# Routing from raw rows with centred weights, values factored out of the attention, attention in and behind the expert loop

**Profile.** One profiled execution on the slowest core, in us unless ns is written; L12 is line 12 of the kernel. 1 busy time (PEld: TensorE's weight loads), 2 busy tenths in 40 slices (PEclk: granted clock), 3 DMA queues, 4 the chain that ended last, 5 costly groups with the idle time before them and its releaser, 6 DMA issues.

```text
span 184.4 us, 3859 instructions
## 1 busy us (share of the span) xinstructions
PE 153.1 (83%) x1223; PEld 142.1 (77%) x1223; DVE 114.4 (62%) x321; ACT 90.4 (49%) x138; POOL 105.4 (57%) x106
## 2 busy tenths in 40 slices
PE   0999499959999987899999999999999999970000
PEld 0459168949899987799999999999999999960000
DVE  0995986996955654556566566556566655635261
ACT  2056588462778563366566556556555654100000
POOL 0145255654302788787777777787777787244050
PEclk9999958996999999999999999999999999998555
DMA  6729989001000011011111111111121132100994
GB/s 173 231 61 282 426 377 437 14 2 46 14 14 14 20 43 41 28 57 44 54 41 43 52 36 43 53 40 43 43 52 43 43 49 35 35 0 0 252 304 127
DMA packets 13930, 17.11 MB, mean 93 GB/s; under 512 B 1760, under 2 KB 12389, under 8 KB 13666
## 3 DMA queue, kind: packets, MB, share of 16 engines
q1 hardware_dynamic: 7586, 10.03, 15.6%
q0 software_dynamic: 2496, 4.66, 9.8%
q10 hardware_dynamic: 3840, 2.32, 4.4%
HBM read 12.81 MB, written 4.65 MB: 95 GB/s over the span
## 4 chain that ended last, share of the span: by engine, by line
PE 67%; DVE 11%; DMA 8%; POOL 6%; issue 4%; ACT 1%; SPq 0%; POOLq 0%
PE bank L1047 16%; PE bank L1039 16%; PE bank L1059 16%; PE bank L898 4%; DMA XN<-expert_rows 3%; PE bank L1021 3%; POOL X L528 3%; POOL expert_rows L520 2%; PE bank L1030 2%; PE bank L913 2%; DMA X<-x 2%; PE bank L904 2%; POOL XG L512 2%; PE bank L984 2%; PE bank L924 2%
## 5 line engine op out<-in xcount | busy, mean ns | idle before, releaser
L520 POOL DMA_INDIRECT expert_rows<-Y,IDX x39 | 42.7, 1095 | 22.2 <-issue 13.4
L419 ACT COPY GU<-Wgu 128x1024 f32 x39 | 40.8, 1046 | 20.7 <-PE bank L1047 20.7
L512 POOL DMA_INDIRECT XG<-xn_rows,IDX x39 | 38.2, 980 | 20.3 <-PE bank L1030 10.0
L1059 PE MATMUL bank<-DN,HG 128*128 128x128 f32 x312 | 41.4, 275 | 1.1 <-DVE Y L832 1.1
L1039 PE MATMUL bank<-XGT,GU 128*128 128x128 f32 x312 | 41.2, 275 | 0.0
L1047 PE MATMUL bank<-XGT,GU 128*128 128x128 f32 x312 | 41.2, 275 | 0.0
L1059 PEld LDWEIGHTS bank<-DN,HG 128*128 128x128 f32 x312 | 38.0, 192 | 1.4 <-DVE HG L821 0.7
L1047 PEld LDWEIGHTS bank<-XGT,GU 128*128 128x128 f32 x312 | 38.2, 193 | 0.0
L1039 PEld LDWEIGHTS bank<-XGT,GU 128*128 128x128 f32 x312 | 38.0, 192 | 0.0
L446 ACT ACTIVATE SG<-bank 128x512 f32<-128x512 f32 x39 | 23.3, 598 | 25.7 <-PE bank L1039 25.7
L821 DVE TENSOR_TENSOR HG<-SG,bank 128x512 f32<-128x512 f32 x39 | 26.8, 688 | 11.2 <-PE bank L1047 8.2
(11 more groups left out here) (131 smaller groups left out, 161.3 us busy)
## 6 DMA issues: line engine op xcount, KB each, us to landing
Wgu<-gate_up SPq DMA_DIRECT2D x1, 4096.0 KB, 12.4
Wd<-down SPq DMA_DIRECT2D x1, 2048.0 KB, 18.1
xn_rows<-XN SPq DMA_DIRECT2D x4, 256.0 KB
XN<-expert_rows SPq DMA_DIRECT2D x4, 256.0 KB, 5.3
XNT<-expert_rows ACTq DMA_DIRECT2D x4, 256.0 KB, 6.1
out<-X SPq DMA_DIRECT2D x3, 256.0 KB, 2.3
XG<-xn_rows,IDX POOLq DMA_INDIRECT x39, 2.5
expert_rows<-Y,IDX POOLq DMA_INDIRECT x39, 2.4
```

The costliest lines, as they stand in the source:

```text
L419: nc.scalar.copy(GU[:, r].rearrange("p k i -> p (k i)"), Wgu[:, bass.ds(e * (2 * I), 2 * I)]).then_inc(gate_up_placed, 1)
L512: nc.gpsimd.indirect_dma_start(XG[:, r], None, xn_rows, bass.IndirectOffsetOnAxis(IDX[:, s, 0:1], 0)).then_inc(gathered[r], 16)
L520: nc.gpsimd.indirect_dma_start(expert_rows, bass.IndirectOffsetOnAxis(IDX[:, s, 1:2], 0), Y[:, r], None, bounds_check=TOP * T, oob_is_err= ...
L1059: last = mm(bank[4][:, 0:D], HG[:, r, c * P:(c + 1) * P], DN[:, r, c * D:(c + 1) * D], start=(c == 0), stop=(c == IC - 1))
```

**Starting point.**

| what | value |
|---|---|
| median time of 3 runs | 186.69 us |
| time of the profiled execution | 186.31 us |
| span in the profile | 184.4 us |
| busy: PE, DVE, ACT, POOL | 153.1, 114.4, 90.4, 105.4 us |
| chain that ended last: PE, DVE, DMA, POOL | 67%, 11%, 8%, 6% |
| first gate product on the chain | at 51.43 us |
| last result of the loop (VectorE, L832) | from 166.32 us |
| granted PE clock 20 to 30 us, 40 to 50 us, 70 to 165 us | 0.66, 0.83, 1.00 |
| PE busy, 70 to 120 us | 48.56 of 50 us |
| DVE, ACT, POOL busy, 70 to 120 us | 30.26, 27.94, 38.46 us |

**Reference program.**

```python
xn = _layernorm(x, axis=-1)                       # x: 4 x 512 x 128, eps 1e-5
x = x + _L0_attn_ref(xn, w_qkv, w_out, b_out) + _L0_ffn_ref(xn, router_w, gate_w, up_w, down_w)

# attention: linear, 16 heads of 8
q, k = elu(q) + 1, elu(k) + 1
kv = einsum('bnhd,bnhm->bhdm', k, v)
z = 1.0 / (einsum('bnhd,bhd->bnh', q, k.sum(axis=1)) + 1e-06)
out = einsum('bnhd,bhdm,bnh->bnhm', q, kv, z).reshape(b, n, d) @ w_out.T + b_out

# experts: 8 of width 512, top 2
probs = softmax(xf @ router_w.T)
topk_p, topk_i = top_k(probs, 2); topk_p = topk_p / topk_p.sum(-1)
for e in experts:
    mask = (topk_i == e).any(-1)
    mean_w = (topk_p * (topk_i == e)).sum() / max(mask.sum(), 1)
    out = out + mask * ((silu(xf @ gw.T) * (xf @ uw.T)) @ dw.T) * mean_w
```

**Change tried.**

- Raw rows X are turned into XT. The router weights are centred (a product with a matrix that is 1/128 minus the identity, both signs negative), and logits are raw row times centred weight; no division by the deviation stands ahead of the choice of experts.
- Queries and keys come from XT and centred weights, tile by tile, scaled by the row's inverse deviation as ScalarE takes them out of PSUM. No values are made: the outer product of normalised rows and keys is summed over a batch, and multiplied with the value weights once for each batch.
- All 16 tiles are normalised on GpSimd, for the gather's source and for that outer product.
- Ranks are summed over tiles in PSUM by a product for each tile; several small operands of the choice lie in a PSUM bank.
- The expert weights are loaded at the start, on ScalarE's queue behind half of the rows.
- Rows lie 4 to a partition ("p c" in place of "c p"), so a partition's part of a batch is 2 KB in one piece.
- The loop over slots is written out, on all engines, with two pairs of PSUM banks. Between slots it holds the attention up to the first four of eight pairs of numerators; the other four, the turning and the projection follow behind the loop.

```diff
-        x_d = x.rearrange("(q c p) d -> q p c d", p=P, c=TPB)
+        x_d = x.rearrange("(q p c) d -> q p c d", p=P, c=TPB)
...
+ATTN_FROM, ATTN_EVERY = 3, 4
+NUM_FROM, NUM_EVERY = 18, 2
+BIAS_FROM = 26
...
         @block.sync
+            sp.dma_start(K[:, 0:NFIRST], const[:, 0:NFIRST]).then_inc(first_const_loaded, 16)
             for q in range(0, NBATCH, 2):
                 sp.dma_start(quarter(X, q), x_d[q]).then_inc(x_loaded[q], 16)
             sp.dma_start(Wqvkr[:], wqvkr).then_inc(attn_weights_loaded, 16)
+            sp.dma_start(K[:, NFIRST:NCONST], const[:, NFIRST:NCONST]).then_inc(const_loaded, 16)
...
-            sp.dma_start(Wgu[:], gate_up).then_inc(gate_up_loaded, 16)
-            sp.dma_start(Wd[:], down).then_inc(down_loaded, 16)
...
         @block.scalar
+            act.dma_start(Wr[:], wqvkr[:, 3 * D:3 * D + E]).then_inc(router_loaded, 16)
             for q in range(1, NBATCH, 2):
                 act.dma_start(quarter(X, q), x_d[q]).then_inc(x_loaded[q], 16)
+            act.dma_start(Wgu[:], gate_up).then_inc(gate_up_loaded, 16)
+            act.dma_start(Wd[:], down).then_inc(down_loaded, 16)
...
+            def take_pair(j):
+                act.wait_ge(qk_made, j + 1)
+                if j == 0:
+                    act.wait_ge(rs_ready, 1)
+                for c in range(2):
+                    t = 2 * j + c
+                    last = nc.scalar.activation(QKt[:, t], qk_bank(j)[:, c * 2 * D:(c + 1) * 2 * D], ACT.Identity,
+                                                scale=rs[:, t:t + 1])
+                last.then_inc(qk_taken, 1)
...
         @block.gpsimd
-            for t in range(NT - POOL_TILES, NT):
+            pool.wait_ge(rs_ready, 1)
+            for t in range(NT):
                 nc.gpsimd.tensor_scalar(XN[:, t], X[:, t], mv[:, t, 0:1], rs[:, t:t + 1],
-                                        ALU.subtract, ALU.mult).then_inc(xn_last_ready, 1)
+                                        ALU.subtract, ALU.mult).then_inc(xn_ready, 1)
...
         @block.vector, ahead of the loop
+            for t in range(NT):
+                if t % TPB == 0:
+                    dve.wait_ge(x_loaded[t // TPB], 16)
+                last = v.bn_stats(stats[:, t], X[:, t])
...
+            dve.wait_ge(logits_made, NBATCH)
+            step(v.tensor_reduce(top[:, 0], logits, AX_X, ALU.max))
+            step(v.tensor_tensor(Ls[:], logits, over_experts(top[:, 0]), ALU.subtract))
...
         @block.vector, in the loop
+            def cap(b):
+                dve.wait_ge(exp_terms, b + 1)
+                v.tensor_scalar(quarter(EX, b), quarter(EX, b), 1.0, None, ALU.min).then_inc(capped, 1)
+            def phi(b):
+                dve.wait_ge(capped, b + 1)
+                dve.wait_ge(qk_taken, 2 * b + 2)
+                v.scalar_tensor_tensor(quarter(EX, b), quarter(QKt, b), 1.0, quarter(EX, b), ALU.add,
+                                       ALU.max).then_inc(phi_ready, 1)
+            def key_sums(b):
+                dve.wait_ge(phi_ready, b + 1)
+                v.tensor_reduce(S4[:, b], quarter(EX, b)[:, :, D:2 * D].rearrange("p c d -> p d c"),
+                                AX_X, ALU.add).then_inc(key_sums_ready, 1)
...
         @block.tensor
+            def queries_and_keys(j):
+                if j >= 4:
+                    pe.wait_ge(qk_taken, j - 3)
+                for c in range(2):
+                    t = 2 * j + c
+                    ins = mm(qk_bank(j)[:, c * 2 * D:(c + 1) * 2 * D], XT[:, t * P:(t + 1) * P], WQKc[:],
+                             start=True, stop=True)
+                ins.then_inc(qk_made, 1)
...
+            def places(k):
+                first, last = k == 0, k == TOP - 1
+                flat = OH[:, k].rearrange("p t e -> p (t e)")
+                ins = mm(bank[0][:, P:P + NT * E], ones16[:], flat, start=first, stop=last)
+                if last:
+                    ins.then_inc(totals_made, 1)
+                mm(bank[1][:, 0:NT * E], upper16[:], flat, start=first, stop=False)
+                for t in range(NT - 1):
+                    after = NT - 1 - t
+                    ins = mm(ranks[:, t + 1:NT], ones16[:], OH[:, k, t].unsqueeze(1).to_broadcast([P, after, E]),
+                             start=False, stop=last and t == NT - 2)
...
+            def turn_queries(b):
+                for c in range(TPB):
+                    last = tp(bank[7][:, c * P:(c + 1) * P], EX[:, b * TPB + c, 0:D], ident)
+            def outer(b):
+                for c in range(TPB):
+                    last = mm(bank[2][:, 0:D], XN[:, b * TPB + c], EX[:, b * TPB + c, D:2 * D],
+                              start=(c == 0), stop=(c == TPB - 1))
+            def key_values(b):
+                mm(bank[2][:, D:2 * D], Gs[:, b % 2], Wqvkr[:, D:2 * D], start=True, stop=True)
+                mm(bank[2][:, 2 * D:2 * D + 1], S4[:, b], ones[:, 0:1], start=True, stop=True).then_inc(kv_made, 1)
...
+            for s in range(NS):
+                if s + 1 < NS:
+                    gate(s + 1)
+                if s + 2 < NS:
+                    rows_turned(s + 2)
+                if s + 1 < NS:
+                    up(s + 1)
+                if s:
+                    lower(s - 1)
+                b, part = divmod(s - ATTN_FROM, ATTN_EVERY)
+                if 0 <= b < NBATCH and part == 0:
+                    turn_queries(b)
+                    outer(b)
+                if 0 <= b < NBATCH and part == 1:
+                    key_values(b)
+                j, part = divmod(s - NUM_FROM, NUM_EVERY)
+                if 0 <= j < EARLY and part == 0:
+                    numerators(j)
+                if s == NS - 2:
+                    turn_out(0)
+            numerators(4)
+            numerators(5)
+            lower(NS - 1)
+            turn_out(1)
+            numerators(6)
+            project_out(0)
+            numerators(7)
+            project_out(1)
+            for b in range(2, NBATCH):
+                turn_out(b)
+                project_out(b)
-            with pe.Fori(1, NR - 1) as i:
-                turn(i)
```

More of the change, by code:

```diff
@@ L40 @@
 NO_ROW = 2 * TOP * T
-_SIZES = dict(ident=P, upper=P, ones=P, prefix=P, total=E, rev=E, tiles=NS, lanes=P,
-              below=E * E, code=TOP * NT, heads=D, headsel=H, experts=E, powers=RING)
+GROUP = 8
+TO_WHOLE = 1.5 * 2 ** 23
+_SIZES = dict(ident=P, rev=E, below=E * E, experts=E,
+              upper=P, tiles=NS, lanes=P, code=TOP * NT, heads=D, headsel=H, powers=RING)
+NFIRST = P + E + E * E + E
 COL, _at = {}, 0
@@ L427, in _, with activate, copy_queries @@
-            for b in range(NBATCH):
+            def activate(s):
+                act.wait_ge(gate_made, s + 1)
+                if s >= RING:
+                    act.wait_ge(hidden_ready, s - RING + 1)
+                nc.scalar.activation(SG[:, s % RING], gate_bank(s)[:], ACT.Silu).then_inc(silu_ready, 1)
+            def copy_queries(b):
+                act.wait_ge(queries_turned, b + 1)
+                nc.scalar.copy(PQT[:, b * SEQ:(b + 1) * SEQ], bank[7][:]).then_inc(queries_copied, 1)
@@ L459, in _ @@
-            activate(0, 0, first=True)
-            place_gate_up(RING - 1, first_ids[RING - 1])
-            projection_taken(NBATCH - 1)
-            turn(0, first=True)
-            with act.Fori(1, NR - 1) as i:
-                turn(i)
-            turn(NR - 1, last=True)
-            for r in range(RING):
-                act.wait_ge(scattered[r], 16 * NR)
-            for q in LOAD_ORDER:
-                act.dma_start(quarter(second_rows, q), er_d[1, q]).then_inc(second_loaded[q], 16)
+                nc.scalar.copy(OT[:, b % 2], turn_out_bank(b)[:]).then_inc(ot_copied, 1)
@@ new lines, in _ @@
+            act.wait_ge(word_ready, 1)
+            act.wait_ge(gate_up_loaded, 16)
+            ids = experts_of(act, 0)
+            place_gate_up(0, ids[0])
+            place_gate_up(1, ids[1])
+            activate(0)
+            place_gate_up(2, ids[2])
+            for s in range(NS):
+                if s % RING == 0 and s + RING < NS:
+                    ids = experts_of(act, s // RING + 1)
+                if s + RING < NS:
+                    place_gate_up(s + RING, ids[s % RING])
+                if s + 1 < NS:
+                    activate(s + 1)
+                n = s - ATTN_FROM - 1
+                if n >= 0 and n % ATTN_EVERY == 0 and n // ATTN_EVERY < NBATCH:
+                    copy_queries(n // ATTN_EVERY)
@@ L471, in _ @@
+            for b in range(NBATCH):
+                outputs_turned(b)
             act.wait_ge(last_ready, 1)
@@ L530, in add_bias @@
                                         ALU.add).then_inc(bias_added, 1)
-            for s in range(RING):
-                gather(s)
-            for s in range(RING, AHEAD):
+            for s in range(AHEAD):
                 gather(s)
@@ new lines, in _ @@
+            signal(v.tensor_copy(rev, over_tiles(k_("rev"))))
+            dve.wait_ge(router_made, 1)
```

(160 more changed lines are left out.)

804 lines of the change are left out of this document (282 added, 522 removed).

**Estimate beforehand.** It took three stages to set the end: the opening until the first gate product, the loop with TensorE full, and the drain. 186.7 - 16.4 (opening) + 8 (loop), drain even, gave 178.3 us, range 171 to 185.

**After the run.** New time over old: 1.0598, so slower.

The changed kernel takes 198.02 us (median of 4 runs, 195.38 to 198.26), against 186.4 us before: a ratio of 1.0598, 95% interval 1.0515 to 1.0682. The forecast was 178.3 us. The profiled execution took 195.38 us with a span of 193.5 us, the shortest of its runs; the other spans were 195.8 to 196.4 us. Why it was the shortest is taken up behind the third experiment.

A forecast was written before the change was run, and what follows sets the result against it.

The forecast's parts named there:

- step two: Loop: attention adds about 9 us of TensorE time, projections save 3, cooled clock and waits cost 2; net 8 us lost.
- Step one: Opening: index lists near 26 us, GpSimd's 16 normalised tiles until 32, first gate product at 35 us; 16.4 us gained.
- Step three: Drain: attention's end mostly hidden beside scatter and loads, 1 us lost; loads in 2 KB pieces, 1 us gained.
- The case against: Opening, loop, drain: GpSimd and VectorE block until 42 us, slot waits, 3 us uncovered; about 191 us; slower 0.07.

The follow-up runs named there:

- the third experiment: Changed kernel with the four bias additions on GpSimd after slots 8, 16, 24 and 32 in place of 26 to 29: 195.44 us.

**Why the prediction was wrong.**

**The main cause: small loads starved beside large ones.** The change issues 6 MB of expert weights at the start, on ScalarE's queue, while 0.56 MB of weights and constants are still to come on SyncE's. In the changed kernel 237 KB of constants took 17.7 us to land (20.3 us) and the bias, whose semaphore the attention weights share, landed at 22.5 us. GpSimd had the casts of those constants ahead of all 16 normalised tiles, and TensorE had products of the attention weights ahead of the ranking products; TensorE idled 10.6 us and VectorE 14.9 us. So the first gather was issued at 40.36 us, as late as before (40.28), although the choice of experts started 6.1 us sooner. With the expert weights only moved behind the small loads, on SyncE's queue, the kernel took 188.25 us in place of 198.02, and the first gather came at 33.17 us. And in the kernel before, the early weights alone turned 185.96 us into 200.1 (a single run). These 9.8 us are most of the 11.6 by which the change is slower, and half of the 19.7 us between forecast and result: 188.25 us is still 10 us above the forecast, and 1.1% above the kernel before on its chip. The other half is the loop, step two.

What let them starve: rows. The same 6 MB on the same queue, in rows of 8 KB in place of 32 and 16 KB, let the constants land at 12.6 us and the kernel take 190.36 us; the number of packets of 8 KB and more rose from 273 to 785, by as many as there are more such rows (256, then 768). Here a queue with rows of 0.5 to 2 KB got a small share of the bandwidth beside one with rows of 32 KB. The Trainium skill, "DMA: Bandwidth & Descriptors", section "Queues, rings and completion order", says that each transfer engine takes turns between its queues by whole packets; the three landing times of the constants (20.3 us beside large rows, 12.6 beside 8 KB rows, 7.8 with the weights behind them) agree. How strictly the turns are taken no run here shows.

**Step one, the opening: "I take the first gate product at 35 us: 16.4 us gained".** It failed; the first gate product came at 43.99 us, 7.4 us gained. The step asked what the choice of experts waits for and took for granted that the constants would be there, as they were at 8.5 us in the kernel before. It saw that GpSimd's normalised tiles would bind, and that was right once the loads were in time: with the weights behind the small loads the tiles ran from 15.35 to 30.25 us and the first gate product started at 36.83 us. The forecast had no term for these loads at all, neither for the 6 MB that the change moves to the start nor for the small ones beside them. The choice of experts started at 11.95 us, not at 9.5: it waited for TensorE's products of the logits, not only for the statistics; with the loads in time the index lists were there at 28.1 us, forecast 26, and neither bound.

**Step two, the loop: "about 9 us of TensorE time", 3 us of projections gone, 2 us for a cooled clock and small waits, net 8 us lost.** From the first gate product to the last result are 130.8 us, before 114.9: 15.9 us lost. That attention between the slots is paid in TensorE's time was right, and the size was off. Turned queries and outer products were as forecast, 1.33 us a batch, 5.3 in all, and four pairs of numerators 2.0. What was mis-sized:
- The value products stand in the loop for 1.4 us a batch (one slot of 4.20 us among slots of 2.79), 5.6 us in all, not 1.8. Of these 2.9 us are TensorE waiting (four times 0.7) for VectorE's copy of the outer product, which it can only make after the slot's result. TensorE's order has nothing else in that place.
- Of the projections that go, only 1.4 us (0.44 and 0.94) stood behind the first gate product before; the others stood ahead of it, in the stretch that the opening's term already counted. The forecast took 3 us off here.
- The bias additions stand in four slots in a row, as before, now in mid-loop, and leave GpSimd behind: TensorE waits 3.3 us for rows, before 2.2. Spread over the loop, 2.6 us of the time came back (195.44 us), and 2.75 in the kernel with the small loads first (188.25 to 185.5).
- The first slots ran at the lower clock, the first gate product 2.05 us in place of 0.89; TensorE had been idle for 4.02 us while the first rows were gathered. From the first gate product to the fourth are 9.8 us (43.99 to 53.82), before 7.9 with 1.4 us of projections among them: about 3.4 us for clock and small waits, forecast 2.

The two pairs of numerators and the first turning ahead of the last down product had no term and needed almost none: from the third-last result to the last are 3.53 us, before 3.33, as TensorE otherwise waits there for the result before.

Without all of the attention between and behind the slots the kernel took 184.25 us, and from the first gather to the end 11.3 us less in the traces. Before the change that work ran while VectorE built the lists of rows and while the first rows were gathered; it kept the first gate product 11.2 us behind the first gather (3.6 us after), and the loop was free of it but for the last projections. So moving it gave 7.5 us between the first gather and the first gate product, against the 15.9 us lost behind that.

**Step three, the drain: even (1 us lost to the attention's end, 1 us gained by loads in 2 KB pieces).** The net held. From the last result to the end are 18.7 us, before 18.1; without the attention's end 19.1. The attention's last addition ended 8.5 us behind the last result (183.29 - 174.78) and released the first sum, which without the attention came 6.05 us behind the last result; yet the last sum ended 14.62 us behind it, without the attention 14.25. The two terms that cancel were not measured apart.

**The sum.** The forecast's terms against the spans: opening 16.4 forecast and 7.4 found, loop 8 lost forecast and 15.9 found, drain 0 and 0.6. That makes 9.1 us more, 184.4 to 193.5 us. The medians differ by 11.6 us, 2.5 more, as the profiled run was the shortest of its kernel; what the others lost it in was not traced.

**The case against, as written, named other causes.** It had GpSimd and VectorE holding each other up until 42 us and waits in most slots, at 191 us. With the small loads in time the sixteen tiles ended at 30.25 us. Slots without attention take 2.79 us as before (in the run without attention TensorE was busy for 69.77 of 70 us), so neither the written-out program nor two pairs of banks cost anything there.

**What to carry to other kernels.**

Before moving a large load to an early place, list the small ones still under way on the other queues and what stands behind them in each engine's order: give a transfer a term for the company it keeps, by the length of its rows as well as by its bytes. Put the small loads first on one queue, or cut the rows of the large one. And work moved into a loop that TensorE fills is paid in full, with its waits; it is free only where the engine was idle, here while the experts are chosen and the first rows gathered, between the last down products, and behind the last slot. Loads that are needed at different times want semaphores of their own: here products of weights that landed at 13.6 us waited for a bias that landed at 22.5 us (no run tested what parting them gives).

**What was not expected of the hardware.**

- A 64 KB load can take 21 us: in the kernel before with the expert weights moved to the start, the bias, issued at 2.8 us beside 6 MB on another queue, landed at 23.7 us.
- GpSimd's normalised tile took 0.78 us at the shortest and 2.18 us at the longest in the changed kernel, and sixteen took 12.4 to 15.0 us in the six traces of it and its variants; the two longest in the changed kernel (1.42 and 2.18 us) ran while VectorE built the index lists, and in the trace of the 8 KB rows, where the lists came later, none took over 0.80. In that trace, while GpSimd cast constants (12.8 to 15.2 us), two VectorE steps on 16 columns took 0.94 and 1.01 us, which take 0.17 us in the changed kernel's trace:

```profile
12.83 1.22 POOL L459 CAST tiles<-K 128x1248 f16<-128x1248 f32 x1
13.13 0.94 DVE L561 TENSOR_TENSOR newt<-rstd 128x16 f32<-128x16 f32 x1
...
14.15 1.04 POOL L461 CAST lanes<-K 128x1024 f16<-128x1024 f32 x1
14.20 1.01 DVE L565 TENSOR_TENSOR newt<-newt,var 128x16 f32<-128x16 f32 x1
```

  Each ends within 0.03 us of the cast beside it. The Trainium skill, "SBUF — State Buffer", section "Who interferes with whom", says that VectorE and GpSimd share a pair of ports, and that a VectorE instruction with two inputs in SBUF contends there with a GpSimd instruction that reads SBUF; these two rows agree.
- Rows of 2 KB loaded faster in the drain (4.4 us to landing, against 5.3 and 6.1 us before; 4.2 to 5.3 in the six traces with such rows), and the end did not come sooner. All eight loads now stand on one queue and are issued over 3.6 us; whether that took the gain back, no run shows.
